# Cross-attention of a decoder layer: high and low parts of keys and queries stacked along the contraction axis through DRAM

## The diff under test

The two parts of keys and queries are no longer multiplied in three passes. Each is stored to DRAM and loaded again so that three copies stand under one another in the contraction rows: (k high, k low, k high) against (q high, q high, q low), for one pair of heads 6 x 16 = 96 rows, plus a mask row and two rows of the maximum's parts. The zeros of the block-diagonal queries are set once, and GpSimd no longer spreads the queries. Heads go in pairs; row maxima take one head (100 rows) at a time, 16 matmuls and reductions instead of 13. Keys and queries are made for batch b+1 in position b, in two parts instead of three, and three stack buffers rotate. The values' bias is folded into the output projection's weights at the start, the values are evacuated by ScalarE, and the context's low part is made by GpSimd.

```diff
-PARTS = [(0, 5), (5, 5), (10, 6)]
-PR = 96
+PARTS = [(0, 8), (8, 8)]
+PR = 128
+PAIRS = N2 // 2
+STACK = 6 * D2
+MASK_ROW, MAX_ROW, ROWS = STACK, STACK + 1, STACK + 3
...
+            def stack_queries(x):
+                if live(x):
+                    sp.wait_ge(q_evac, x.n + 1)
+                    sp.dma_start(io["queries"][x.p].rearrange("a t r s -> r (a t) s"),
+                                 raw(q_parts[:, :, :, :]).rearrange("r a t s -> r (a t) s")).then_inc(q_out, 16)
+                    sp.wait_ge(q_out, 16 * x.n + 16)
+                    for copy, part in enumerate((0, 0, 1)):
+                        heads = io["queries"][x.p, part].rearrange("t (j h d) s -> h d (t j) s", j=PAIRS // 2, h=2)
+                        for h in range(2):
+                            r = 2 * D2 * copy + D2 * h
+                            sp.dma_start(raw(q_stack[r:r + D2, x.s, :, h, :]), heads[h]).then_inc(q_in[x.s], 16)
+
+            def stack_keys(x):
+                if live(x):
+                    sp.wait_ge(k_evac, 2 * x.n + 2)
+                    sp.dma_start(io["keys"][x.p].rearrange("a t r s -> r (a t) s"),
+                                 raw(k_parts[:, :, :, :]).rearrange("r a t s -> r (a t) s")).then_inc(k_out, 16)
+                    sp.wait_ge(k_out, 16 * x.n + 16)
+                    for copy, part in enumerate((0, 1, 0)):
+                        r = 2 * D2 * copy
+                        sp.dma_start(raw(k_stack[r:r + 2 * D2, x.s, :, :]),
+                                     io["keys"][x.p, part].rearrange("t (j r) s -> r (t j) s", j=PAIRS // 2)).then_inc(k_in[x.s], 16)
...
+            def position(at):
+                now = at(0)
+                load_x1(at(2))
+                load_context(at(2))
+                load_residual(at(-1))
+                load_mask(at(1))
+                if live(now) and now.p == 0 and not (isinstance(now.n, int) and now.n == 2 * (X * KE - 1)):
+                    fetch(now.n)
...
+                stack_queries(at(1))
+                stack_keys(at(1))
+                stack_maxima(now)
...
+            def rows(x, t):
                 if t == 0:
-                    if first(b):
-                        pe.wait_ge(ones_set, len(ROWS))
-                    pe.wait_ge(k_evac, 3 * b + 3)
-                    pe.wait_ge(mask_in[p], 24 * slot(b, p))
-                pe.wait_ge(blk_ready, 6 * b + part + 1)
+                    pe.wait_ge(q_in[x.s], 96 * x.third + 96)
+                    pe.wait_ge(mask_in[x.s], 16 * x.third + 16)
+                    pe.wait_ge(k_in[x.s], 48 * x.third + 48)
...
-                pe.matmul(stream_ps[t % 3][0:w, 0:SC], q_hi[0:MASK_ROW + 1, p, col:col + w],
-                          k_hi[0:MASK_ROW + 1, p, part, :], start=True, stop=True).then_inc(score_ready, 1)
+                pe.matmul(stream_ps[t % 3][0:S, 0:SC], q_stack[0:MASK_ROW + 1, x.s, t // 2, t % 2, :],
+                          k_stack[0:MASK_ROW + 1, x.s, t // 2, :], start=True, stop=True).then_inc(score_ready, 1)
...
-                for i, (k, q) in enumerate(passes(k_hi, k_lo, q_hi, q_lo)):
-                    last = pe.matmul(exp_ps[e % 2][0:n, 0:w], k[0:MAX_ROW + 1, p, part, c0:c0 + n],
-                                     q[0:MAX_ROW + 1, p, col:col + w], start=(i == 0), stop=(i == 2))
+                for i in range(2):
+                    last = pe.matmul(exp_ps[e % 2][0:n, 2 * S * i:2 * S * i + 2 * S], k_stack[:, x.s, 2 * r + i, c0:c0 + n],
+                                     q_stack[:, x.s, 2 * r + i, :, :].rearrange("r h s -> r (h s)"), start=True, stop=True)
...
+            def position(at):
+                now, coming, then, old, far = at(0), at(1), at(-1), at(-2), at(2)
+                if live(coming):
+                    queries(coming)
+                if live(old):
+                    project(old)
+                for e in range(12):
+                    if live(then):
+                        shifted(then, e)
+                    if live(now):
+                        for t in range(4 * e // 3, 4 * (e + 1) // 3):
+                            rows(now, t)
+                    if e in (1, 6) and live(coming):
+                        keys(coming, e // 6)
+                    if e in (4, 7, 10) and live(then):
+                        attend(then, (e - 4) // 3)
...
+                if live(then):
+                    attend(then, 3)
+                if live(far):
+                    turn_x1(far)
+                if live(coming):
+                    values(coming, 0)
+                if live(now):
+                    maxima(now)
+                if live(coming):
+                    values(coming, 1)
+                    values(coming, 2)
+                if live(then):
+                    sums(then)
```

More of the change, by code:

```diff
@@ L9 @@
+from collections import namedtuple
 from contextlib import ExitStack
@@ L565, in fetch @@
                   .then_inc(mem["gate_up_in"], 16)
[L567 to L575, removed]
+            def position(at):
[6 more added lines that the diff above has]
+                    fetch(now.n)
+                if isinstance(now.n, int) and now.n == 3:
                     sp.dma_start(io["sorted"][X * ROOM:, :].rearrange("(p r) e -> p r e", p=128),
                                  zeros[:, :].unsqueeze(1).to_broadcast([128, IDLE * SLOTS // 128, E + 1])).then_inc(zeros_out, 16)
[L579 to L586, removed]
+                stack_queries(at(1))
+                stack_keys(at(1))
+                stack_maxima(now)
             sp.dma_start(mem["k_w"], io["k_w"]).then_inc(kw_in, 16)
-            load_context(0)
+            load_context(Batch(0, 0, 0, 0, 0))
             sp.dma_start(mem["v_w"], io["v_w"]).then_inc(vw_in, 16)
@@ L609, in _ @@
         def _(pool):
[L611 to L627, removed]
-                                               ALU.mult).then_inc(blk_ready, 1)
-                    if i == 0 and live(b - 2):
-                        pool.wait_ge(var_ready, b - 1)
-                        pool.tensor_tensor(rstd[:, :], veps[:, :], half[:, :], ALU.pow).then_inc(rstd_ready, 1)
-                if live(b - 3):
-                    o = 1 - p
-                    pool.indirect_dma_start(out=io["sorted"], out_offset=bass.IndirectOffsetOnAxis(ap=slot_of[:, o:o + 1], axis=0),
-                                            in_=y[:, o, :], in_offset=None).then_inc(x2_out[o], 16)
@@ new lines, in context_lo, with scatter @@
+            def context_lo(x):
+                if live(x):
+                    pool.wait_ge(c_hi_made, x.n + 1)
+                    wait(pool, v_ready, 3 * (x.n - 1))
+                    pool.tensor_tensor(c_lo[:, x.p], c_T[:, :, :], raw(c_hi[:, x.p]), ALU.subtract).then_inc(c_split, 1)
+            def scatter(x):
+                if live(x):
+                    pool.indirect_dma_start(out=io["sorted"], out_offset=bass.IndirectOffsetOnAxis(ap=slot_of[:, x.p:x.p + 1], axis=0),
+                                            in_=y[:, x.p, :], in_offset=None).then_inc(x2_out[x.p], 16)
@@ L641, in _, with turn_x1 @@
         def _(pe):
[L642 to L646 removed]
+            first = lambda x: isinstance(x.n, int) and x.n == 0
+            def turn_x1(x):
+                pe.wait_ge(x1_in[x.p], 16 * x.half + 16)
+                wait(pe, k_evac, 2 * x.n)
                 for k in range(KE):
[L648 removed]
+                    last = pe.transpose(front_ps[:, S * k:S * k + S], x1_nat[:, x.p, 128 * k:128 * k + 128], ident[0:S, 0:S])
@@ L649, in turn_x1, with queries @@
                 last.then_inc(x1T_ready, 1)
-            def front(b, p):
-                pe.wait_ge(c_split, b + 1)
-                wait(pe, max_done, 13 * b)
-                for part in range(3):
-                    for i, (w, c) in enumerate(passes(wk_hi, wk_lo, c_hi, c_lo)):
-                        for k in range(KE):
-                            last = pe.matmul(stream_ps[part][0:PR, 0:SC], w[:, k, PR * part:PR * part + PR], c[:, p, k, :],
-                                             start=(i == k == 0), stop=(i == 2 and k == KE - 1))
-                    last.then_inc(k_ready, 1)
-                pe.wait_ge(x1T_evac, b + 1)
-                for part in range(3):
+            def queries(x):
+                if first(x):
+                    pe.wait_ge(wq_made, 2)
+                pe.wait_ge(x1T_evac, x.n + 1)
+                for t in range(2):
@@ L678, in rows, with keys @@
-            def rows(b, p, t):
-                part, col, w = TILES[t]
-                if t == 0:
-                    if first(b):
-                        pe.wait_ge(ones_set, len(ROWS))
-                    pe.wait_ge(k_evac, 3 * b + 3)
-                    pe.wait_ge(mask_in[p], 24 * slot(b, p))
-                pe.wait_ge(blk_ready, 6 * b + part + 1)
+            def keys(x, t):
+                if t == 0:
+                    if first(x):
+                        pe.wait_ge(w_split, 1)
+                    pe.wait_ge(c_split, x.n + 1)
```

(195 more changed lines are left out.)

482 lines of the change are left out of this document (202 added, 280 removed).

## The computation

```python
q = (x @ q_w + q_b).reshape(b, n, h, d)                   # n = 100 tokens, h = 16, d = 16
kv = (context @ kv_w + kv_b).reshape(b, s, 2, h, d)       # s = 361
k, v = kv[:, :, 0], kv[:, :, 1]
attn = jnp.einsum('bnhd,bshd->bhns', q, k) * d ** -0.5
attn = jnp.where(context_mask[:, None, None, :], -jnp.inf, attn)
attn = jax.nn.softmax(attn, axis=-1)
out = jnp.einsum('bhns,bshd->bnhd', attn, v).reshape(b, n, c)
return out @ proj_w + proj_b
```

## The kernel as it stood

| | value |
|---|---|
| median of three runs | 1546.88 us |
| span of the profiled execution | 1544.0 us |
| TensorE matmul busy | 1420.4 us (92%) |
| VectorE busy | 1067.2 us (69%) |
| ScalarE busy | 729.0 us (47%) |
| GpSimd busy | 557.6 us (36%) |
| DMA over the span | 43 GB/s mean |
| reduction of scores to row maxima (L952) | 416 times, 530 ns each |
| exp of scores (L811) | 384 times, 506 ns each |

### One profiled run, no edit

How to read it: one execution, slowest core, us unless ns; L and a number is a source line. 1 busy time by engine, 2 the same in 40 slices (tenths; PEclk the granted TensorE clock), 3 DMA queues, 4 the chain that set the end, 5 groups by cost and what they waited for, 6 DMA issues and landing times. The chain is left out here.

```text
span 1544.0 us, 33929 instructions
## 1 busy us (share of the span) xinstructions
PE 1420.4 (92%) x10786; PEld 1216.9 (79%) x10787; DVE 1067.2 (69%) x2485; ACT 729.0 (47%) x2193; POOL 557.6 (36%) x483
## 2 busy tenths in 40 slices
PE   6999999999975999999999999999999629999997
PEld 5899989999974888888888888888888417777775
DVE  6988998898874777777777777777777413344433
ACT  7888778878841443443443444444344202222221
POOL 2454444545545342343343244244234021122112
PEclk9999999999996999999999999999999859999999
DMA  3000100010003121011111111111100061011000
GB/s 144 12 12 23 33 24 15 26 32 11 21 22 102 50 77 50 27 55 52 40 54 52 27 49 52 49 45 53 48 26 25 9 191 58 30 31 31 29 28 14
DMA packets 39019, 66.82 MB, mean 43 GB/s; under 512 B 7785, under 2 KB 28745, under 8 KB 38442
## 3 DMA queue, kind: packets, MB, share of 16 engines
q1 hardware_dynamic: 33690, 51.39, 10.9%
q0 software_dynamic: 3968, 7.63, 1.6%
q10 hardware_dynamic: 1296, 7.01, 1.4%
HBM read 53.73 MB, written 12.78 MB: 43 GB/s over the span
## 5 line engine op out<-in xcount | busy, mean ns | idle before, releaser
L811 ACT ACTIVATE down<-b_bank 120x300 f32<-120x300 f32 (+3 forms) x384 | 194.1, 506 | 273.8 <-PE b_bank L708 269.6
L952 DVE TENSOR_REDUCE b_neg_max<-b_bank 125x1 f32<-125x361 f32 (+1 forms) x416 | 213.6, 530 | 104.8 <-PE b_bank L690 104.5
L626 POOL TENSOR_TENSOR b_q_hi<-b_qT_hi,b_block_of 96x500 fp32r<-96x500 f32 (+1 forms) x96 | 109.1, 1161 | 444.0 <-DVE b_qT_hi L894 444.0
L312 POOL TENSOR_TENSOR a_diag<-a_probs,a_ident 100x800 f32<-100x800 f32 x64 | 125.3, 1958 | 216.8 <-ACT a_probs L267 216.6
L267 ACT ACTIVATE a_probs<-a_scores,a_neg_max 100x100 f32<-100x100 f32 x512 | 185.7, 366 | 4.3 <-DVE a_share L359 4.2
L1168 PE MATMUL c_bank<-gate_up,c_x_T 128*128 x512 | 158.7, 463 | 0.6 <-ACT c_x_T L1218 0.6
L690 PE MATMUL b_bank<-b_k_hi,b_q_hi 97*125 97x362 f32 (+1 forms) x416 | 142.8, 346 | 2.9 <-DVE b_neg_max L952 1.9
L708 PE MATMUL b_bank<-b_q_hi,b_k_hi 98*120 98x300 f32 (+3 forms) x384 | 142.7, 372 | 0.3
L1168 PEld LDWEIGHTS c_bank<-gate_up,c_x_T 128*128 128x128 f32 x512 | 95.7, 192 | 49.5 <-issue 2.7
L708 PE MATMUL b_bank<-b_q_hi,b_k_lo 98*120 98x300 f32 (+3 forms) x384 | 132.4, 345 | 0.0
L708 PE MATMUL b_bank<-b_q_lo,b_k_hi 98*120 98x300 f32 (+3 forms) x384 | 132.2, 344 | 0.0
(11 more groups left out here) (185 smaller groups left out, 3478.9 us busy)
## 6 DMA issues: line engine op xcount, KB each, us to landing
down<-in_ctxT SPq DMA_DIRECT2D x32, 362.0 KB, 3.0
gate_up<-in_gate_up SPq DMA_DIRECT2D x15, 704.0 KB, 5.5
gate_up<-x SPq DMA_DIRECT2D x64, 100.0 KB
down<-in_down ACTq DMA_DIRECT2D x8, 768.0 KB, 8.8
c_x_tile<-sorted SPq DMA_DIRECT2D x32, 128.5 KB, 2.1
a_x_raw<-in_xT SPq DMA_DIRECT2D x9, 400.0 KB, 4.4
a_x_nat<-in_x SPq DMA_DIRECT2D x8, 400.0 KB
x<-a_y SPq DMA_DIRECT2D x8, 400.0 KB
```

Of the source, the lines that this page charges most:

```text
L312: pool.tensor_tensor(diag[:, c % 2].rearrange("s i b t -> s (i b) t"), probs[:, c % 2].rearrange("s i b t -> s (i b) t"), eye, ALU.mult).t ...
L626: pool.tensor_tensor(cols, raw(q[:, part, :]).unsqueeze(1).to_broadcast([PR, n, S]), block_of[:, h0:h0 + n].unsqueeze(2).to_broadcast([PR, ...
L811: act.activation(probs[0:n, j, col:col + w], exp_ps[e % 2][0:n, 0:w], ACT.Exp).then_inc(exp_done, 1)
L952: dve.tensor_reduce(neg_max[0:w, t:t + 1], stream_ps[t % 3][0:w, 0:S2], AX_X, ALU.max, negate=True).then_inc(max_done, 1)
```

## A guess before measuring

Taking TensorE as the bound, it cut a position from 22.5 to about 20 us, minus 2.4 us times 32, and added 10 us at the start: 1547 - 77 + 10 = 1480 us, 8 times in 10 between 1420 and 1545.

## Measured

Run time went up by 5.3%.

| | before | after |
|---|---|---|
| median of the timed runs | 1546.41 us (4 runs, 1545.93 to 1552.57) | 1629.18 us (4 runs, 1624.85 to 1638.18) |
| ratio | | 1.0534, 95% interval 1.0496 to 1.0572 |
| span of the profiled execution | 1544.0 us | 1623.6 us |
| first / last issue of the row maxima's transfer | 497.5 / 1201.7 us | 532.7 / 1278.7 us |
| a position, between those two (divided by 31) | 22.72 us | 24.06 us |

The kernel became slower by 83 us in the runs and by 79.6 us between the two profiles. The last rows split the latter: 35.2 us until the first maxima are on their way, 31 x 1.34 = 41.8 us in the steady positions, 2.6 us behind them.

The account below looks back on a forecast made before the run.

Parts of the forecast that it names:

- Bound by TensorE before: Where the change acts, a 22.5 us position was said to hold 22.1 us of matmuls against 16.8 us of VectorE.
- Some 17 us of matmuls are left: TensorE's matmul time per position after the change, from exp scores, keys and queries falling and the maxima's matmuls rising.
- the exp scores: Matmuls of the exp scores: 14,400 columns a batch falling to 4,800 at 0.47 ns each, minus 4.5 us.
- The gap in front of the projection, put at 3 us: New TensorE idle time while the output projection waits for the division, with only the queries, under 1 us, to fill it.
- 17 + 3 = about 20 us: Length of a position after the change: some 17 us of matmuls plus 3 us of new idle time.
- The DMA path as the danger: Added key and query copies through DRAM: keys land about 23 us into a position, the next scores want them at 24.
- one microsecond of slack: Keys split at 12 us land at about 23 us, after store and loads; the next scores want them at 24.
- The prediction's own way to a slower kernel, "about 1575 us": DMA waits 3 to 4 us longer, one in-order queue also issuing weights and context: positions 23 us; slower given 0.15.
- Ten microseconds at the start, for the first pass through DRAM: At the kernel's start the first batch must pass through DRAM before its first score: plus about 10 us.

## Review

### Why the prediction was wrong

The main cause of the measured outcome: TensorE lost its full load, and with it the full clock. A position (the pipeline's work for one batch) went from 22.72 to 24.06 us, 41.8 us in all. The change took some 4 us of matmuls out of every position, but it opened a gap in front of the output projection, where TensorE waits 2.49 us for VectorE's division; behind the gap the granted clock is mostly at half for about 3 us; and the copies through DRAM fill the DMA engines so that the row maxima land 6.3 us after their issue, just as late as the gap and the projection end. With only the reciprocal left out the kernel took 1614.82 us, with only the copies of keys and queries left out 1605.51 us, with both 1501.32 us, against 1629.18 us with both in place and 1546.41 us before. The rest, 35.2 of 79.6 us, is a longer start.

- **Bound by TensorE before:** right. It was busy 22.4 of 22.8 us in a steady position; the prediction read 22.1 of 22.5 us only because its window was cut shorter than a position. A mean position was 22.72 us.
- **"Some 17 us of matmuls are left":** too low. Between positions at full clock TensorE's busy time went from 22.4 to 18.16 us, a fall of 4.2 us where 5.3 us were forecast by counting columns. The term that was mis-sized is the exp scores: their matmuls were busy 8.64 us in a position before and 5.08 us after, 3.6 us less where 4.5 us were forecast. Keys lost 1.1 us (forecast 1.0), queries 0.2 us (forecast 0.3), and the scores for the maxima gained 0.3 us (forecast 0.5). These times by line overlap, so they do not add up exactly. Why the exp scores lost less than their columns say was not taken apart.
- **The gap in front of the projection, put at 3 us:** the mechanism was right and the size nearly so, 2.49 us. What the sum lacked are the other waits: 0.85 us for a reduction, since the scores for the maxima run in turn with 16 reductions on VectorE, and 0.42 us for the normalized rows, beside shorter ones. All gaps together are 3.90 us at full clock. So the sum "17 + 3 = about 20 us" should have been 18.2 + 3.9 = 22.1 us, and that alone would have left a gain of only 0.6 us a position, some 20 us.
- **The clock, missing from the sum:** this is the step that failed outright. Every term was priced at full clock, although the page showed a lower one wherever TensorE had idled, as at the change of stages. In the usual position the clock is 0.50 for some 3 us behind the gap and the projection takes 3.60 us instead of 1.97 us. Over 29 positions the same matmuls kept TensorE busy 19.93 us against 18.16 us at full clock: 1.8 us a position that the sum had at nothing, some 55 us over the 31 positions, by this estimate. (No run changed the clock alone; the figure compares positions with the same matmuls at different clocks.) That turns the small gain left above into the loss. The other 0.4 us are further waits, for the maxima and in front of the queries. The kernel before had the full clock in every steady position because TensorE hardly idled; with gaps it did not keep it.
- **The DMA path as the danger:** named, but judged by the wrong transfer. The prediction asked whether the keys come in time and found one microsecond of slack. The keys were in time; the two small rows of the maxima, issued just behind them, were late. With the copies of keys and queries left out they landed in 1.8 us, with them in 6.3 us. Given a queue of their own, with the reciprocal left out, they still took 6.4 us, and the kernel took 1659.72 us. The rate was off as well: at 305 GB/s the added traffic looked light, while the hardware queue really moved 85.86 MB in 56.4% of 620 us, or 246 GB/s, with the pieces of 400 bytes among them. In the kernel after this costs little time of its own (8.7 us of waits for the maxima from 600 to 1200 us), since the division's gap hides it; that is why leaving out the copies alone brought a mere 0.44 us a position.
- **The prediction's own way to a slower kernel, "about 1575 us":** longer waits in the DMA path were to make positions of 23 us. The direction is what came, but not by that reason: the positions are 24.06 us, and waits for transfers are only a small part of them. The start is longer too.
- **Ten microseconds at the start, for the first pass through DRAM:** the copies cost just that, 10.2 us with them left out, but the start grew by 35.2 us. The fills of three rows on VectorE take 7.3 and 4.1 us and stand in front of the first queries, for whose low part TensorE waits 9.69 us; moving the fills to GpSimd brought 5.2 us. The remaining some 20 us (if the two savings add up, which no run tested) are not taken apart; the trace shows the keys and queries of the first batch made in a position of their own in front.

The start of the kernel after (start, duration, engine, line, operation), VectorE's rows and those of the DMA issues:

```profile
485.43 7.30 DVE L1047 MEMSET b_k_stack<- 3x8688 f32 x1 [1.86 <-issue]
493.68 4.06 DVE L1048 MEMSET b_q_stack<- 3x4800 f32 x1 [0.95 <-issue]
...
498.21 0.55 DVE L934 SCALAR_TENSOR_TENSOR b_q_parts<-b_bank,b_q_bias,b_q_parts 128x100 fp32r<-128x100 f32 x2
```

```profile
505.78 0.38 SPq L569 DMA_DIRECT2D keys<-b_k_parts  x1
509.93 1.29 SPq L574 DMA_DIRECT2D b_k_stack<-keys  x3
...
532.65 0.59 SPq L581 DMA_DIRECT2D b_q_stack<-b_max_hi  x1
```

The keys' store takes from 505.78 us until the loads can be issued at 509.93 us, and VectorE's first reduction of scores starts at 518.24 us: about 12 us from stored keys to usable scores, with nothing beside them to hide it.

### What to carry to other kernels

Work taken from a full engine may have been what covered a wait elsewhere; before it is removed, list what every wait was hidden by, and price what remains at the clock that the trace shows where the engine has gaps. When two limits end at nearly the same moment, the list of waits shows only the later one, and removing either alone shows next to nothing: test them together as well as apart (here 14, 24 and 128 us). Large copies that are in time themselves can still delay a small transfer that is not, and here another queue did not help it (6.4 us against 6.0 us to land).

### What the hardware showed unexpectedly

- Behind about 2.5 us without a matmul the granted clock was 0.50 for some 3 us in most positions, yet in five of 29 with the same gap it stayed at 1.00 (726.57 to 748.63 us). Twice it also fell behind a wait of only 0.85 us, for some 6 us. What decides between these cases no run here shows. The same kernel's positions last from 22.06 to 27.45 us, and its runs spread over 13 us, where the kernel before spread over 7 us.
- A transfer of 6.2 KB took 1.8 us to land with the DMA engines mostly free (a share of 0.20 in the position shown, without the copies) and 6.3 us among the copies (0.65); issuing it from another engine left 6.4 us.
- A fill of 3 partitions by 8688 elements took VectorE 7.30 us: with the whole stack filled at the same place instead, 99 partitions by 8688 elements, it took 7.30 us as well. The time went by the elements in a partition, and three rows were no cheaper than 99.
